# Output weights applied to the pooled features ahead of the attention product, and a shorter GroupNorm chain

**Profiler page.** The page is one execution under the profiler, slowest core; times in us unless marked ns, Lnnn a source line. Parts: engine busy times, 40 slices in busy tenths (PEclk is TensorE's granted clock), DMA queues, the critical chain, the costliest instruction groups (busy, mean ns, idle before and its releaser), DMA issues.

```text
span 273.5 us, 3593 instructions
## 1 busy us (share of the span) xinstructions
PE 260.0 (95%) x1174; PEld 160.9 (59%) x1174; DVE 181.7 (66%) x310; ACT 150.6 (55%) x228; POOL 178.2 (65%) x101
## 2 busy tenths in 40 slices
PE   5598899999999999999999999999999998989995
PEld 5575584656545656666655555665556765446851
DVE  3779989886587668843768865967772162376934
ACT  2546367448933863434565557336545689633562
POOL 8204803866399989666845999989799998900000
PEclk9979999999999999999999999999999999999999
DMA  7606001220000131000013001000000000000224
GB/s 230 270 0 154 3 1 38 42 76 0 4 1 0 40 88 30 0 0 4 0 38 77 2 1 38 0 4 0 0 0 3 0 0 2 0 0 2 79 77 153
DMA packets 4625, 9.97 MB, mean 36 GB/s; under 512 B 832, under 2 KB 1024, under 8 KB 4608
## 3 DMA queue, kind: packets, MB, share of 16 engines
q1 hardware_dynamic: 4464, 9.73, 12.4%
q10 hardware_dynamic: 144, 0.01, 0.0%
HBM read 3.42 MB, written 2.10 MB: 20 GB/s over the span
## 4 chain that ended last, share of the span: by engine, by line
PE 81%; DVE 8%; POOL 4%; DMA 2%; ACT 2%; issue 1%; SPq 0%; DVEq 0%; POOLq 0%; ACTq 0%
PE ps L1072 20%; PE ps L975 11%; PE ps L1056 11%; PE ps L1057 10%; PE ps L910 7%; PE ps L911 6%; PE ps L912 6%; DVE mx L794 4%; POOL esum L483 3%; PE ps L1033 3%; PE ps L1039 3%; PE ps L986 2%; DMA wraw<-w_all 2%; PE ps L1027 1%; DVE q L787 1%
## 5 line engine op out<-in xcount | busy, mean ns | idle before, releaser
L483 POOL TENSOR_TENSOR esum<-esum,ex 128x1024 f32<-128x1024 f32 x47 | 112.2, 2387 | 16.1 <-ACT ex L666 11.8
L794 DVE TENSOR_REDUCE mx<-ps 128x1 f32<-128x512 f32 x128 | 82.5, 682 | 39.0 <-PE ps L975 37.8
L666 ACT ACTIVATE ex<-ps 128x1024 f32<-128x1024 f32 x64 | 65.4, 1023 | 56.9 <-PE ps L1057 56.0
L1072 PE MATMUL ps<-ex,vt 128*64 128x512 f32 x256 | 61.9, 604 | 0.0
L1056 PE MATMUL ps<-qhh,khl 128*128 128x512 f32 x128 | 52.0, 406 | 0.7 <-ACT ex L666 0.7
L1057 PE MATMUL ps<-q,k 128*128 128x512 f32 x128 | 50.3, 393 | 0.0
L975 PE MATMUL ps<-khl,qhh 128*128 128x512 f32 (+1 forms) x128 | 48.0, 422 | 0.6 <-DVE mx L794 0.3
L975 PEld LDWEIGHTS ps<-khl,qhh 128*128 128x128 f32 (+1 forms) x128 | 22.8, 187 | 23.7 <-DVE mx L794 9.9
L809 DVE RECIPROCAL rden<-rden 128x128 f32<-128x128 f32 x32 | 29.0, 931 | 6.7 <-ACT rden L586 6.5
L1072 PEld LDWEIGHTS ps<-ex,vt 128*64 128x64 f32 x256 | 15.7, 136 | 29.7 <-issue 26.2
L1056 PEld LDWEIGHTS ps<-qhh,khl 128*128 128x128 f32 x128 | 24.0, 188 | 14.2 <-ACT ex L666 6.8
(11 more groups left out here) (139 smaller groups left out, 362.9 us busy)
## 6 DMA issues: line engine op xcount, KB each, us to landing
xs<-x SPq DMA_DIRECT2D x4, 512.0 KB, 5.7
qhh<-qhh SPq DMA_DIRECT2D x16, 128.0 KB, 2.3
k<-khl SPq DMA_DIRECT2D x8, 256.0 KB, 3.5
out<-xs SPq DMA_DIRECT2D x8, 256.0 KB, 2.0
wraw<-w_all SPq DMA_DIRECT2D x1, 640.0 KB, 8.5
wraw<-w_all SPq DMA_DIRECT2D x1, 512.0 KB, 6.1
q<-stage SPq DMA_DIRECT2D x16, 2.0 KB
ww<-ww_all SPq DMA_DIRECT2D x1, 128.0 KB, 8.2
```

Source lines behind the costliest of these rows:

```text
L483: nc.gpsimd.tensor_tensor(e, a, ex[:, g % EXP_BUFS, :], ALU.add).then_inc(summed, 1)
L666: nc.scalar.activation(ex[:, g % EXP_BUFS, :], flat[:, cols(g % 2, 2 * HALF)], ACT.Exp, scale=SCALE).then_inc(exp_done, 1)
L794: nc.vector.tensor_reduce(mx[:, u % 2, j, n:n + 1], w, axis=AX.X, op=ALU.max).then_inc(freed["dve"], 1)
L1072: last = nc.tensor.matmul(ps[half(h), ACC, :], vt[:, p // 2, t, c:c + HC], ex[:, g % EXP_BUFS, cols(h)], start=(t == 0), stop=(t == TILES ...
```

**Old kernel.**

- median of 3 runs: 275.49 us (275.03 to 275.52)
- profiled execution: its own time, its span: 275.27 us, 273.5 us
- PE busy: 260.0 us (95%)
- DVE, POOL, ACT busy: 181.7, 178.2, 150.6 us
- chain that ended last: PE 81%, DVE 8%, POOL 4%
- y products L1033, w products L1039, share of that chain: 3%, 3%
- maxima L794 on DVE: 128 of 682 ns
- reciprocals L809 on DVE: 32 of 931 ns, four to a unit
- additions L827 on DVE, 512 columns from PSUM: 8 of 749 ns

**Task.**

```python
h = group_norm(x)                            # 32 groups
q, k, v = conv1x1(h, wq), conv1x1(h, wk), conv1x1(h, wv)
x1 = x + conv1x1(softmax(q k / 16) v, wo)
g = maxpool2(conv1x1(x1, g_w))               # 128 channels, 256 positions
f = softmax(x1^T maxpool2(x1))               # 1024 x 256
y = f g^T                                    # 1024 x 128
out = batch_norm(conv1x1(y, W_w)) + x1       # 256 channels
```

**Patch.** Before, y = f g and then w = W y, each as float32 matmuls. Now W is multiplied into g first (`wg`), which also does away with the transposition `gT`; the result and the transposed probabilities `pT` are each split into a high and a low fp32r part (ScalarE rounds, VectorE subtracts), and w is one split product over both halves of the keys. The copies of y disappear. In the GroupNorm, the mean's bank in PSUM also holds the following steps, epsilon goes into the bias of the square root on ScalarE, which reads PSUM, and the copy of the deviation falls away. x is loaded in 8 transfers instead of 4. The value products and the copies of their sums become tasks of their own. All four lists are reordered.

```diff
 PROLOGUE
-    ('bnvar', 0), ('warm', (0, 10)), ('stats', 0), ('stats', 1), ('gmean', 0), ('dev', 0), ('wlo', 'k'), ('whi', 'q'),
-    ('gvar', 0), ('warm', (1, 2)), ('whi', 'k'), ('gain', 0), ('norm', (0, 0)), ('norm', (0, 1)), ('normlo', (0, 0)),
-    ('warm', (2, 9)), ('wlo', 'q'), ('k', (0, 0)), ('normlo', (0, 1)), ('q', (0, 0)), ('stats', 2), ('k', (0, 1)),
+    ('warm', (0, 8)), ('stats', 0), ('stats', 1), ('gmean', 0), ('bnvar', 0), ('warm', (1, 2)), ('wlo', 'k'),
+    ('whi', 'k'), ('gain', 0), ('whi', 'q'), ('gvar', 0), ('norm', (0, 0)), ('warm', (2, 20)), ('norm', (0, 1)),
+    ('normlo', (0, 0)), ('wlo', 'q'), ('k', (0, 0)), ('q', (0, 0)), ('normlo', (0, 1)), ('stats', 2), ('stats', 3),
...
 TAIL
-    ('g', (1, 0)), ('recip', (7, 0)), ('recip', (7, 1)), ('recip', (7, 2)), ('recip', (7, 3)), ('osplit', 7),
-    ('onorm', 7), ('y', (0, 0)), ('gpool', (1, 0)), ('osplitlo', 7), ('gT', (1, 0)), ('out', (1, 0, 1)),
-    ('out', (1, 1, 1)), ('phi', (1, 1)), ('xhi', (1, 1)), ('philo', (1, 1)), ('w', (0, 0, 0)), ('xlo', (1, 1)),
-    ('y', (0, 1)), ('w', (0, 1, 0)), ('f', (1, 0)), ('f', (1, 1)), ('probs', (1, 0)), ('f', (1, 2)),
-    ('probs', (1, 1)), ('f', (1, 3)), ('w', (0, 0, 1)), ('w', (0, 1, 1)), ('probs', (1, 2)), ('pT', (1, 0, 0)),
-    ('probs', (1, 3)), ('xbn', (1, 0)), ('pT', (1, 1, 0)), ('g', (1, 1)), ('pT', (1, 0, 1)), ('pT', (1, 1, 1)),
-    ('gT', (1, 1)), ('y', (1, 0)), ('gpool', (1, 1)), ('y', (1, 1)), ('w', (1, 0, 0)), ('w', (1, 1, 0)),
-    ('w', (1, 0, 1)), ('w', (1, 1, 1)), ('xbn', (1, 1)),
+    ('recip', (7, 0)), ('recip', (7, 1)), ('recip', (7, 2)), ('osplit', 7), ('recip', (7, 3)), ('g', (1, 0)),
+    ('onorm', 7), ('gpool', (1, 0)), ('osplitlo', 7), ('wg', (1, 0)), ('xhi', (1, 1)), ('out', (1, 0, 1)),
+    ('out', (1, 1, 1)), ('phi', (1, 1)), ('w', (0, 0, 0)), ('philo', (1, 1)), ('w', (0, 1, 0)), ('xlo', (1, 1)),
+    ('f', (1, 0)), ('f', (1, 1)), ('probs', (1, 0)), ('f', (1, 2)), ('f', (1, 3)), ('probs', (1, 1)),
+    ('probs', (1, 2)), ('w', (0, 0, 1)), ('probs', (1, 3)), ('w', (0, 1, 1)), ('pT', (1, 0, 0)), ('xbn', (1, 0)),
+    ('g', (1, 1)), ('gpool', (1, 1)), ('pT', (1, 1, 0)), ('wg', (1, 1)), ('pT', (1, 0, 1)), ('pT', (1, 1, 1)),
+    ('w', (1, 0, 0)), ('w', (1, 1, 0)), ('xbn', (1, 1)), ('w', (1, 0, 1)), ('w', (1, 1, 1)),
...
 SyncE
-                    sp.dma_start(xs[:, i, :], x[i]).then_inc(x_loaded[i], 16)
+                    for n in range(NH):
+                        sp.dma_start(xs[:, i, cols(n)], x[i][:, cols(n)]).then_inc(x_loaded[i, n], 16)
 ScalarE
+                elif kind == "gvar":
...
+                    nc.scalar.activation(w[:, 6:8], w[:, 4:6], ACT.Sqrt, bias=eps[:, 0:1]).then_inc(std_ready, 1)
+                elif kind == "wg":
+                    nc.scalar.activation(wgh[:, b, n, :], w[:, 0:C], ACT.Copy).then_inc(wg_hi, 1)
 VectorE
-                    nc.vector.tensor_scalar(spread[:, arg * CC:(arg + 1) * CC], w[:, 0:CC], GN_EPS, None,
-                                            ALU.add).then_inc(freed["dve"], 1)
...
+                elif kind == "wg":
+                    nc.vector.tensor_tensor(wgl[:, b, n, :], w[:, 0:C], wgh[:, b, n, :].bitcast(F32),
+                                            ALU.subtract).then_inc(freed["dve"], 1)
+                elif kind == "pT":
+                    nc.vector.tensor_tensor(pt_lo(b, kc, i), w, pt_hi(b, kc, i).bitcast(F32),
+                                            ALU.subtract).then_inc(freed["dve"], 1)
 TensorE
-                    last = nc.tensor.transpose(w[:, 0:KH], gx[:], ident[:])
+                    last = nc.tensor.matmul(w[:, 0:C], gx[:], ww[:], start=True, stop=True)
...
-                        last = nc.tensor.matmul(w, gt[:, b, kc, :], pt[:, CC * b + kc, cols(n)], start=(kc == 0),
-                                                stop=(kc == NH - 1))
...
-                    last = nc.tensor.matmul(w, ww[:, cols(mo, P)], yv[:, cols(n)], start=True, stop=True)
+                    last = split_product(w, [(wgh[:, b, kc, cols(mo, P)], wgl[:, b, kc, cols(mo, P)],
+                                              pt_hi(b, kc, n), pt_lo(b, kc, n)) for kc in range(NH)])
```

More of the change, by code:

```diff
@@ L66 @@
     0: [
[L67 to L71, removed]
@@ new lines @@
+        (4, 'max', (1, 0, 1)), (6, 'max', (1, 6, 1)), (6, 'max', (1, 2, 0)), (7, 'lo', ('k', (1, 0))),
+        (7, 'max', (1, 4, 1)), (8, 'values', 0), (8, 'values', 1), (8, 'max', (1, 5, 1)), (8, 'max', (1, 1, 0)),
+        (10, 'max', (1, 6, 0)), (10, 'max', (1, 1, 1)), (11, 'k', (1, 1)), (11, 'lo', ('k', (1, 1))),
+        (11, 'max', (1, 2, 1)), (11, 'max', (1, 5, 0)), (14, 'values', 2), (14, 'values', 3), (14, 'max', (1, 3, 0)),
+        (15, 'max', (1, 7, 0)), (15, 'max', (1, 3, 1)), (15, 'max', (1, 7, 1)), (17, 'q', (1, 1)),
@@ new lines @@
+        (17, 'max', (2, 4, 1)), (18, 'shift', 1), (20, 'lo', ('q', (1, 1))), (20, 'values', 4), (20, 'values', 5),
+        (20, 'max', (2, 4, 0)), (20, 'max', (2, 2, 1)), (21, 'max', (2, 1, 0)), (22, 'max', (2, 5, 0)),
+        (23, 'max', (2, 0, 1)),
+    ],
+    1: [
+        (0, 'max', (2, 2, 0)), (1, 'norm', (1, 0)), (1, 'acc', 0), (1, 'values', 6), (1, 'values', 7),
+        (1, 'max', (2, 0, 0)), (3, 'max', (2, 6, 1)), (3, 'max', (2, 5, 1)), (4, 'max', (2, 3, 0)),
+        (6, 'normlo', (1, 0)), (6, 'max', (2, 1, 1)), (7, 'normlo', (1, 1)), (7, 'max', (2, 7, 0)), (8, 'values', 8),
+        (8, 'den', 0), (11, 'max', (2, 6, 0)), (11, 'norm', (1, 1)), (12, 'max', (2, 3, 1)), (13, 'max', (2, 7, 1)),
+        (13, 'recip', (0, 0)), (13, 'max', (3, 0, 0)), (14, 'values', 9), (14, 'values', 10), (14, 'shift', 2),
+        (14, 'max', (3, 0, 1)), (15, 'max', (3, 3, 1)), (16, 'max', (3, 4, 0)), (17, 'max', (3, 1, 0)),
+        (19, 'max', (3, 6, 0)), (20, 'max', (3, 4, 1)), (20, 'values', 11), (20, 'values', 12), (20, 'values', 13),
+        (20, 'max', (3, 2, 1)), (20, 'max', (3, 5, 1)), (21, 'recip', (0, 1)), (21, 'recip', (0, 2)),
+        (22, 'max', (3, 5, 0)),
+    ],
@@ new lines @@
+    2: [
+        (0, 'max', (3, 3, 0)), (0, 'max', (3, 2, 0)), (1, 'values', 14), (1, 'values', 15), (1, 'max', (3, 1, 1)),
+        (3, 'max', (3, 6, 1)), (4, 'q', (2, 0)), (5, 'acc', 1), (6, 'max', (3, 7, 0)), (6, 'lo', ('q', (2, 0))),
+        (6, 'k', (2, 0)), (6, 'k', (2, 1)), (7, 'max', (3, 7, 1)), (7, 'onorm', 0), (8, 'values', 16),
+        (8, 'values', 17), (8, 'lo', ('k', (2, 0))), (8, 'den', 1), (10, 'recip', (0, 3)), (11, 'q', (2, 1)),
+        (13, 'lo', ('q', (2, 1))), (13, 'lo', ('k', (2, 1))), (15, 'recip', (1, 0)), (16, 'v', (1, 0)),
+        (16, 'recip', (1, 1)), (18, 'max', (4, 1, 0)), (19, 'max', (4, 4, 1)), (19, 'shift', 3),
+        (19, 'recip', (1, 2)), (20, 'values', 18), (20, 'values', 19), (20, 'values', 20), (20, 'values', 21),
+        (20, 'values', 22), (21, 'max', (4, 7, 0)), (21, 'max', (4, 6, 0)), (22, 'max', (4, 0, 0)),
+        (23, 'recip', (1, 3)),
+    ],
@@ new lines @@
+    3: [
+        (0, 'max', (4, 4, 0)), (0, 'max', (4, 5, 0)), (1, 'values', 23), (2, 'max', (4, 5, 1)), (2, 'onorm', 1),
+        (3, 'max', (4, 3, 1)), (3, 'v', (1, 1)), (4, 'max', (4, 2, 0)), (4, 'acc', 2), (5, 'max', (4, 3, 0)),
+        (6, 'max', (4, 2, 1)), (6, 'max', (4, 1, 1)), (8, 'den', 2), (8, 'v', (1, 2)), (8, 'max', (4, 6, 1)),
+        (9, 'max', (4, 0, 1)), (9, 'max', (4, 7, 1)), (13, 'shift', 4), (13, 'values', 24), (13, 'values', 25),
+        (13, 'values', 26), (13, 'values', 27), (15, 'max', (5, 1, 0)), (15, 'v', (1, 3)), (15, 'recip', (2, 0)),
+        (15, 'max', (5, 1, 1)), (17, 'max', (5, 2, 0)), (20, 'recip', (2, 1)), (20, 'recip', (2, 2)),
+        (20, 'values', 28), (20, 'values', 29), (21, 'max', (5, 0, 1)), (22, 'max', (5, 3, 1)), (23, 'acc', 3),
+        (23, 'max', (5, 0, 0)),
+    ],
@@ new lines @@
+    4: [
+        (0, 'recip', (2, 3)), (1, 'max', (5, 5, 1)), (1, 'values', 30), (1, 'values', 31), (1, 'max', (5, 4, 1)),
+        (2, 'q', (3, 0)), (2, 'max', (5, 4, 0)), (2, 'k', (3, 0)), (2, 'k', (3, 1)), (3, 'onorm', 2), (3, 'den', 3),
+        (5, 'lo', ('q', (3, 0))), (6, 'lo', ('k', (3, 0))), (6, 'lo', ('k', (3, 1))), (6, 'recip', (3, 0)),
+        (7, 'max', (5, 7, 0)), (7, 'max', (5, 6, 0)), (7, 'values', 32), (7, 'values', 33), (7, 'max', (5, 5, 0)),
+        (8, 'max', (5, 6, 1)), (12, 'max', (5, 3, 0)), (12, 'max', (5, 2, 1)), (12, 'max', (5, 7, 1)),
+        (12, 'recip', (3, 1)), (13, 'values', 34), (15, 'recip', (3, 2)), (17, 'max', (6, 0, 0)),
+        (17, 'recip', (3, 3)), (18, 'max', (6, 4, 1)), (19, 'max', (6, 5, 0)), (19, 'osplit', 0), (20, 'shift', 5),
+        (20, 'values', 35), (20, 'values', 36), (20, 'values', 37), (22, 'q', (3, 1)), (22, 'max', (6, 1, 0)),
+    ],
@@ new lines @@
+    5: [
+        (0, 'max', (6, 2, 0)), (0, 'acc', 4), (1, 'max', (6, 1, 1)), (1, 'osplitlo', 0), (1, 'onorm', 3),
+        (2, 'values', 38), (2, 'lo', ('q', (3, 1))), (2, 'values', 39), (2, 'max', (6, 3, 1)), (2, 'max', (6, 4, 0)),
```

(143 more changed lines are left out.)

115 lines of the change are left out of this document (25 added, 90 removed), and 3 rows, old and new, of the table LOOP.

**After the run.** Run time went up by 0.67%.

The changed kernel took 277.47 us (median of 11 runs, 276.08 to 278.9) against 275.47 us, a ratio of 1.0067 (95% interval 1.0045 to 1.0088): 1.8 us slower by the ratio, 2.0 us by the medians. I had forecast 273.6 us. The profiled execution was its quickest: 276.08 us, span 274.3 us, so its trace shows only 0.8 us of the loss. TensorE was busy for 259.8 us (260.0 us before), VectorE for 187.7 us (181.7 us before).

The account below looks back on a forecast made before the run. TensorE was taken to set the pace, with the head waiting for VectorE and ScalarE steps. Head -2.6, loop 0 and tail +0.8 took 275.5 to 273.7 us; the forecast given was 273.6 us, between 271.4 and 275.7 us.

Parts of the forecast that it names:

- the head, forecast to gain 2.6 us: Ahead of the loop: an earlier variance root and a filled idle gap, less what VectorE's maxima absorb, gain 2.6 us in all.
- TensorE sets the pace in the loop; about nothing changes there.: Loop: wider products replacing transposes cost 0.6 us; merged value products save about two switches at 0.2 us; net about 0.
- The variance root no longer waits for the second subtraction of weights or for the add: 1.0 us earlier.: Head: the new order frees ScalarE's root from waiting for the second weight subtraction and a VectorE add, put at 1.0 us.
- Twenty warming products instead of nine keep the clock up and save up to 1.75 us.: Head: twenty warming products fill TensorE's 2.28 us idle gap ahead of the first projection, saving up to 1.75 us more.
- VectorE's maxima absorb part.: Head: part of the gain is lost where VectorE's maxima then bind, leaving 2.6 us in all.
- In the tail, dropping y for the first batch gains nothing and its w costs 1.1 us more; the second batch gains 1 us of products and loses 0.7 us to VectorE's subtractions: +0.8 us.: Tail: first batch's w costs 1.1 us more, second batch's products 1 us less, subtractions delay by 0.7 us; net +0.8 us.
- The rival that I named: Head and tail: maxima cut the head's gain to 1 us, tail subtractions cost 2 us, giving 276.5 us; chance of slower 0.12.
- The float32 price: Loop and tail: a wider product was priced at 0.43 us, an fp32r matmul at 0.23 us.

**Why the prediction was wrong.**

The main cause: the head, forecast to gain 2.6 us, lost about 1 us. TensorE had to take the 20 warming products (products of constants that only keep it busy), 4.7 to 7.2 us of work, ahead of the first projection, and what full clock saved on the projections hardly reached the first scores, whose time VectorE's maxima and subtractions set. The second cause: the new tail put its longest chain last, which cost 1.1 to 1.4 us. The loop gained 1.0 us. By the traces, against the one trace of the kernel before:

- ahead of the first score products: +1.1 us in the mean of four traces with this head, against the forecast -2.6 us. They started at 39.0 and 39.7 us in two traces of the changed kernel, at 40.0 us with the second g (batch 1's second half) moved ahead in the tail, at 40.4 us with the old second block put back, and at 38.7 us before.
- from the first to the last score start: -1.0 us (197.2 to 196.2 us).
- behind the last score start: +1.5 us (37.6 to 39.1 us).

The sum is 1.6 us; measured were 1.8 us. That the tail's order costs is shown by experiment: with the second g moved ahead in the tail, the same work in another order, the ratio fell to 1.0013 (0.9987 to 1.0038), and what follows the last score start took 37.7 to 37.8 us in the three traces with that order, 39.1 to 39.2 us in the six others with the new second block. That the rest lies in the head is read from traces: with the old second block put back into the new lists the kernel still stood 0.39% (0.14% to 0.64%) behind, although its trace was 0.6 us shorter from the first scores on. No run took the head's loss away.

Step by step:

- *TensorE sets the pace in the loop; about nothing changes there.* Right in kind, and 0.5 us too cautious: the stretch from the first to the last score start became 1.0 us shorter in the trace of the changed kernel, 0.5 us of it given back at the loop's end: behind the last score start, GpSimd's last sum held the last denominator back until 236.90 us, 1.7 us after it, against 1.2 us before.
- *The variance root no longer waits for the second subtraction of weights or for the add: 1.0 us earlier.* Mis-sized, and misread: only one subtraction stood ahead of it (9.05 to 9.74 us), the second came behind it at 13.81 us, and from the end of the variance product to the root there were 0.7 us to gain in all (9.19 to 9.91 us). The root started 0.52 us earlier in the first trace and the first normalisation 0.30 us earlier (10.35 against 10.65 us). In six of nine other traces the latter came at 10.9 to 11.3 us: there the first weights, behind x in eight transfers, could be rounded only at 8.4 to 9.3 us, against 7.8 to 8.1 us in the three traces with x in four. With x in four transfers the first normalisation came at 10.44 us; the time did not follow (1.0059).
- *Twenty warming products instead of nine keep the clock up and save up to 1.75 us.* This step failed, and it carried most of the 2.6 us. I counted what full clock saves on the projections and not what the warming products themselves cost when they run at half clock, nor that TensorE takes them in order ahead of the projection. At full clock they took 4.7 us; in the first trace, at half clock for part, 6.3 us, and the first projection started at 15.25 us, 1.2 us later than before, though its operands were ready at 13.6 us. In four of the eight other traces with 20 products they took about 7 us and it started at 16.15 to 16.4 us. With ten first products instead of eight the clock was up in both traces and the projection started at 14.3 and 14.5 us, still later than the 14.04 us before; a half-clock stretch from about 27 us on then delayed the maxima (VectorE waited 1.95 us at its worst).
- *VectorE's maxima absorb part.* Right in kind, far too small. From the start of the first projection to VectorE's step behind its last maximum it took 20.0 us before and 19.7 us in the three traces with the fold (12 one-column products for the biases) in its new place and the clock up from the projections on: of the up to 1.75 us, 0.3 us arrived. In the five traces with a half-clock stretch there it took 20.4 to 22.5 us. The new place of the fold is a part of it: its 12 products stand between the maxima's products, VectorE waits for them, and with the fold put back the same way took 19.0 us, 0.7 us less. From the last maximum to the first scores the new order gained 0.6 us (4.7 to 4.0 us), which with the fold put back became a loss (5.3 us). So the first trace adds up: 1.2 us later, less 0.3 and 0.6 us, is the 0.3 us by which its first scores came later.
- *In the tail, dropping y for the first batch gains nothing and its w costs 1.1 us more; the second batch gains 1 us of products and loses 0.7 us to VectorE's subtractions: +0.8 us.* Right in size: the stretch behind the second batch's scores of the non-local block grew from 12.4 to 13.2 us, and the first batch's w there took 2.7 us instead of 1.7 us. The reason was in part another: the last products waited for a chain, pooled maximum, `wg`, rounding, subtraction, of which 2.4 us stood ahead of them with TensorE idle for 0.9 us. So the match in size is partly luck. Moving the second g ahead took that wait away, and the kernel came level with the one before (1.0013). So no loss of the new algebra itself shows; its place in the list cost.

The terms added up to 273.7 us, 0.1 us above the forecast that I gave. The rival that I named, VectorE's maxima leaving 1 us of the head's gain and the tail costing 2 us, pointed the right way, but its 276.5 us was still too low, as no gain was left in the head.

The float32 price was right: a float32 matmul of 512 columns took two records of 0.43 us, and each fp32r one 0.23 us. By the Trainium skill, page "FP8 and Floating Point Precision", section "TensorE Precision Notes", a true float32 product makes four passes through the array; the trace agrees, 0.86 / 0.23 = 3.7.

What stays open: what the head would take if the clock stayed up all through it. Every traced variant had a half-clock stretch somewhere in the head, at the warming products, at the projections or among the maxima, and undoing one part (four transfers, ten or nine warming products, the fold) moved it without a measurable gain. The old order of the head as a whole was not tried, and of the kernel before, which itself took 274.2 to 277.2 us in 59 runs beside the experiments, there is one trace.

**What to carry to other kernels.**

Price a warming product as work that stands in the queue: at the clock it may run at, not at the one it is to bring about. Ask which engine the saved time must pass through: here full clock on TensorE's projections brought VectorE's last maximum only 0.3 us nearer, as the new place of the fold alone took 0.7 us of the gain. A stage whose length depends on the clock needs more than one trace, since the quickest run here showed less than half of the loss. When an algebra saves matmuls but adds a rounding and a subtraction to each operand, look at which operand is made last, and start its chain first: that alone was worth 1.1 to 1.4 us here.

**What the runs showed of the hardware.**

The clock's stretches moved from run to run of the same code. Two traces of the changed kernel had the half-clock stretch at 10.4 to 13.8 us and at 28.0 to 31.4 us. Every one of the four traces in which the 20 warming products took about 7 us had begun with eight products, that is, with TensorE idle from about 6.8 us to the means' product at 7.5 us or later; the four traces with ten, the kernel before among them, had no such late rise. Three other traces with eight and the same gap rose in time, or fell later. That the gap brings the late rise about is not shown. By the Trainium skill, page "TensorE: Matmul & The Clock Gate", section "What's actually happening", the engine starts from the lower of two levels, 1.2 and 2.4 GHz; the 40 records at 4.71 us and at 7.15 us fit a stay at the lower one for about two thirds of the longer time.

The granted clock in the view by stretch read 1.00 ahead of the first clock record, which in the kernel with four transfers of x came near 14 us, whatever the engine did: 16 records of warming products in 10 to 13 us and 23 in 13 to 16 us stood side by side under that number:

```profile
10.00:13.00 3.00, 3.00 (x16) 3.00 (x15) 2.71 (x7) 1.98 (x4) 0.00 (x0) 1.00 0.52 200
13.00:16.00 3.00, 3.00 (x23) 3.00 (x22) 3.00 (x6) 0.58 (x1) 0.00 (x0) 1.00 0.00 0
```

By the same page of the Trainium skill, section "Seeing it yourself", clock events in a trace can't be fully trusted one by one. In this trace the number 1.00 was no guide either; the lengths of equal matmuls told.

Right behind the float32 products with the values and for the denominators, the first fp32r matmul of 512 columns took 0.42 to 0.44 us instead of 0.23 us, at more than 20 places of the chain of waits in either kernel. Behind float32 transposes it took 0.23 us, as at 265.47 us with the second g moved ahead.
